# Expert layers: token rows turned first, norm taken in rows, then the choice of experts

### What does this kernel compute?

```python
x = input_features (2048 tokens x 128), already normed by the outer layernorm
assign = argmax(x @ centroids.T)              # 8 experts
disp = onehot(assign) * x
mu, var = disp.mean(-1), disp.var(-1)
xn = (disp - mu) * rsqrt(var + 1e-5) * ln_g[e] + ln_b[e]
y = relu(xn @ W1[e] + b1[e]) @ W2[e] + b2[e]  # 128 -> 512 -> 128
out = disp + y                                # of each token's own expert
```

### Which lines change?

PE turns `M.z` (before the inner norm) into token rows as its first work in the layer, ahead of the gate products. VectorE takes mean and variance of each row with `bn_stats` and `bn_aggr` out of PSUM, ScalarE makes the factor from 128 x 4 values per block, GpSimd the shift, and ScalarE's eviction of the rows applies both. The inner norm's eight products with `mean_w`, its 128 x 512 steps on VectorE and ScalarE, and TensorE's wait for `ln_log` are gone. Semaphores are renumbered and some merged.

```diff
 def pe_moe(M, pe, m):
+    for b in range(NBLK):
+        for t in range(4):
+            o = NB * b + 128 * t
+            last = pe.transpose(bank(M, b)[:, t * D:t * D + D], M.z[:, o:o + 128], M.ident[:])
+        last.then_inc(S.rows_turned, 1)
     for t in range(16):
         last = pe.matmul(gate[:, t, :], M.z[:, t * 128:t * 128 + 128], w.cent[:], start=True, stop=True)
     last.then_inc(S.counted, 1)
-    ln_pe(M, pe, M.z, 4 * m.ln_inner)
     pe.wait_ge(S.pick, PICKS * k + 7)
-    pe.wait_ge(M.s.ln_log, 4 * m.ln_inner + 4)
     pe.matmul(bank(M, 7, E_X), w.below[:], f.mine, start=True, stop=True)
     pe.matmul(bank(M, 7)[:, E_X:2 * E_X], M.mean_w[:], f.mine, start=True, stop=True).then_inc(S.counted, 1)
-    for b in range(NBLK):
-        pe.wait_ge(M.s.ln_out, 4 * m.ln_inner + b + 1)
-        for t in range(4):
-            o = NB * b + 128 * t
-            last = pe.transpose(bank(M, b)[:, t * D:t * D + D], M.xc[:, o:o + 128], M.ident[:])
-        last.then_inc(S.rows_turned, 1)
...
 def act_moe(M, act, m):
-    ln_act(M, act, 4 * m.ln_inner)
+    def scale_rows(b):
+        act.wait_ge(S.shifts, 2 * (NBLK * k + b) + 2)
+        for t in range(4 * b, 4 * b + 4):
+            last = nc.scalar.activation(f.xt[:, t, :], bank(M, b)[:, t % 4 * D:t % 4 * D + D], ACT.Identity,
+                                        bias=f.shift[:, t:t + 1], scale=f.factor[:, t:t + 1])
+        last.then_inc(S.rows_taken, 1)
+
     for b in range(NBLK):
-        act.wait_ge(S.rows_turned, NBLK * k + b + 1)
-        nc.scalar.copy(f.xt[:, 4 * b:4 * b + 4, :].rearrange("p t d -> p (t d)"), bank(M, b)).then_inc(S.rows_taken, 1)
+        r = slice(4 * b, 4 * b + 4)
+        act.wait_ge(S.stats, 2 * (NBLK * k + b) + 2)
+        nc.scalar.activation(f.factor[:, r], f.stats[:, r, 1], ACT.Ln, bias=M.eps[:, 0:1]).then_inc(M.s.ln_log, 1)
+        act.wait_ge(M.s.ln_log, 4 * m.scaled_inner + b + 1)
+        nc.scalar.activation(f.factor[:, r], f.factor[:, r], ACT.Exp, scale=-0.5).then_inc(M.s.ln_factor, 1)
+        if b >= 1:
+            scale_rows(b - 1)
+    scale_rows(NBLK - 1)
...
 def dve_moe(M, dve, m):
+    for b in range(NBLK):
+        dve.wait_ge(S.rows_turned, 2 * NBLK * k + b + 1)
+        for t in range(4 * b, 4 * b + 4):
+            last = nc.vector.bn_stats(f.parts[:, t], bank(M, b)[:, t % 4 * D:t % 4 * D + D])
+        last.then_inc(S.stats, 1)
+        dve.wait_ge(S.stats, 2 * (NBLK * k + b) + 1)
+        for t in range(4 * b, 4 * b + 4):
+            last = nc.vector.bn_aggr(f.stats[:, t], f.parts[:, t])
+        last.then_inc(S.stats, 1)
     dve.wait_ge(S.counted, 2 * k + 1)
     nc.vector.tensor_copy(f.lg, gate).then_inc(S.pick, 1)
-    ln_dve_centre(M, dve, M.z, 4 * m.ln_inner)
...
-    ln_dve_scale(M, dve, M.xc, 4 * m.ln_inner)
 
     dve.wait_ge(S.counted, 2 * k + 2)
...
 def pool_moe(M, pool, m):
+    for b in range(NBLK):
+        r = slice(4 * b, 4 * b + 4)
+        pool.wait_ge(S.stats, 2 * (NBLK * k + b) + 2)
+        nc.gpsimd.tensor_scalar(f.shift[:, r], f.stats[:, r, 0], -1.0, None, ALU.mult).then_inc(S.shifts, 1)
+        pool.wait_ge(M.s.ln_factor, 4 * m.scaled_inner + b + 1)
+        pool.wait_ge(S.shifts, 2 * (NBLK * k + b) + 1)
+        nc.gpsimd.tensor_tensor(f.shift[:, r], f.shift[:, r], f.factor[:, r], ALU.mult).then_inc(S.shifts, 1)
     pool.wait_ge(S.pick, PICKS * (k + 1))
```

More of the change, by code:

```diff
@@ L137, in ln_pe, with ln_act @@
         pe.matmul(bank(M, 4 + k), M.mean_w[:], M.ln_sq[:, k, :], start=True, stop=True).then_inc(s.ln_var, 1)
-def ln_act(M, act, n):
+def ln_act(M, act, n, n_scaled):
     s, nc = M.s, M.nc
@@ L148, in ln_act, with ln_dve @@
         nc.scalar.activation(M.ln_rs[:, k, :], bank(M, 4 + k), ACT.Ln, bias=M.eps[:, 0:1]).then_inc(s.ln_log, 1)
-        act.wait_ge(s.ln_log, n + k + 1)
+        act.wait_ge(s.ln_log, n_scaled + k + 1)
         nc.scalar.activation(M.ln_rs[:, k, :], M.ln_rs[:, k, :], ACT.Exp, scale=-0.5).then_inc(s.ln_factor, 1)
-def ln_dve(M, dve, src, dst, n):
+def ln_dve(M, dve, src, dst, n, n_scaled):
     ln_dve_centre(M, dve, src, n)
-    ln_dve_scale(M, dve, dst, n)
+    ln_dve_scale(M, dve, dst, n_scaled)
 def ln_dve_centre(M, dve, src, n):
@@ L163, in ln_dve_centre, with ln_dve_scale @@
                                 ALU.subtract).then_inc(s.ln_centred, 1)
-def ln_dve_scale(M, dve, dst, n):
+def ln_dve_scale(M, dve, dst, n_scaled):
     s, nc = M.s, M.nc
     for k in range(NBLK):
-        dve.wait_ge(s.ln_factor, n + k + 1)
+        dve.wait_ge(s.ln_factor, n_scaled + k + 1)
         nc.vector.tensor_tensor(dst[:, block_of(k)], M.xc[:, block_of(k)], M.ln_rs[:, k, :],
@@ L278, in pe_stack_step @@
         st.wait(S.normed, u - 1)
-        pe.sem_inc(M.s.pe_waited)
+        pe.sem_inc(M.s.waited)
         for c in range(4):
@@ L659, in pool_stack_tokens @@
     f, nc = stack_buffers(M), M.nc
-    pool.sem_inc(M.s.pool_waited)
+    pool.sem_inc(M.s.waited)
     nc.gpsimd.tensor_copy(f.sh[0:64, buf, WIN:WIN + T], M.z[0:64, bass.ds(tok, T)])
@@ L1332, in moe_buffers @@
                          at=(16, E_X), place=(16,), past=(MOE_TILES, E_X), owner=(MOE_TILES,),
-                         xt=(16, D), xs=(SLOTS, 2, D), xe=(2, MT), hid=(2, 4, MT), y=(2, MT), yt=(2, 2, D),
+                         parts=(16, 6), stats=(16, 2), factor=(16,), shift=(16,), xt=(16, D), xs=(SLOTS, 2, D), xe=(2, MT), hid=(2, 4, MT), y=(2, MT), yt=(2, 2, D),
                          w=(SLOTS, W_ROW)))
@@ L1409, in pe_moe @@
             last = pe.transpose(bank(M, b)[:, t * 128:t * 128 + 128], f.xt[:, 4 * b + t, :], M.ident[:])
-        last.then_inc(S.returned, 1)
+        last.then_inc(S.rows_turned, 1)
 def pe_moe_rows(M, pe, n, i):
@@ L1535, in dve_moe @@
         x, z = M.x[:, block_of(b)], M.z[:, block_of(b)]
-        dve.wait_ge(S.returned, NBLK * k + b + 1)
+        dve.wait_ge(S.rows_turned, NBLK * (2 * k + 1) + b + 1)
         nc.vector.tensor_tensor(z, bank(M, b), z, ALU.add).then_inc(S.residual, 1)
@@ L1575, in pe_program @@
         enter_module(M, pe, m)
-        ln_pe(M, pe, M.x, 4 * m.ln_outer)
-        pe.wait_ge(M.s.ln_out, 4 * m.ln_outer + 4)
+        ln_pe(M, pe, M.x, 4 * m.n)
+        pe.wait_ge(M.s.ln_out, 4 * m.n + 4)
         {"stack": pe_stack, "heads": pe_heads, "single": pe_single, "lead": pe_lead, "moe": pe_moe}[m.kind](M, pe, m)
@@ L1584, in act_program @@
         M.nc.scalar.preload_act_table_set(NAT)
-        ln_act(M, act, 4 * m.ln_outer)
+        ln_act(M, act, 4 * m.n, 4 * m.scaled)
         {"stack": act_stack, "heads": act_heads, "single": act_single, "lead": act_lead, "moe": act_moe}[m.kind](M, act, m)
@@ L1600, in dve_program @@
         enter_module(M, dve, m)
-        ln_dve(M, dve, M.x, M.z, 4 * m.ln_outer)
-        dve.wait_ge(M.s.ln_out, 4 * m.ln_outer + 4)
+        ln_dve(M, dve, M.x, M.z, 4 * m.n, 4 * m.scaled)
+        dve.wait_ge(M.s.ln_out, 4 * m.n + 4)
         {"stack": dve_stack, "heads": dve_heads, "single": dve_single, "lead": dve_lead, "moe": dve_moe}[m.kind](M, dve, m)
@@ L1608, in pool_program @@
         enter_module(M, pool, m)
-        pool.wait_ge(M.s.ln_out, 4 * m.ln_outer + 4)
+        pool.wait_ge(M.s.ln_out, 4 * m.n + 4)
         {"stack": pool_stack, "heads": pool_heads, "single": pool_single, "lead": pool_lead, "moe": pool_moe}[m.kind](M, pool, m)
@@ L1649 @@
 LEAD_SIGNALS = "projected qkv prod reduced step shifted exped att turned at out_projected residual"
-MOE_SIGNALS = """counted pick rows_turned rows_taken scattered loaded_even loaded_odd turned normed first relu second
- y_taken y_turned y_copied stored gathered returned residual"""
+MOE_SIGNALS = """counted pick stats shifts rows_turned rows_taken scattered loaded_even loaded_odd turned normed first relu second
+ y_taken y_turned y_copied stored gathered residual"""
 SHARED_SIGNALS = """const_loaded later_loaded ident_cast stored ln_mean ln_centred ln_squared
- ln_var ln_log ln_factor ln_out pool_waited pe_waited"""
+ ln_var ln_log ln_factor ln_out waited"""
 MODULES = ("causal", "stack", "single", "stack", "lead", "moe", "binary", "moe")
@@ L1720, in hybrid_program @@
             m = Parts()
-            m.n, m.name, m.ln_outer, m.k, m.binary = n, name, norms, calls.get(name, 0), name == "binary"
+            m.n, m.name, m.scaled, m.k, m.binary = n, name, norms, calls.get(name, 0), name == "binary"
             norms += 1
@@ L1728, in hybrid_program @@
                 M.mo = M.mo if m.k else signals(sem, "moe", MOE_SIGNALS)
-                m.kind, m.end, m.ln_inner = "moe", (M.mo.residual, 2 * NBLK * (m.k + 1)), norms
+                m.kind, m.end, m.scaled_inner = "moe", (M.mo.residual, 2 * NBLK * (m.k + 1)), norms
                 norms += 1
```

### What does the profiler show before the change?

The page is one execution under the profiler, slowest core; times in us unless marked ns, Lnnn a source line. Parts: engine busy times, 40 slices in busy tenths (PEclk is TensorE's granted clock), DMA queues, the critical chain, the costliest instruction groups (busy, mean ns, idle before and its releaser), DMA issues.

```text
span 4336.7 us, 165585 instructions
## 1 busy us (share of the span) xinstructions
PE 3894.4 (90%) x69444; PEld 2738.0 (63%) x69444; DVE 2742.2 (63%) x4939; ACT 2681.3 (62%) x5560; POOL 3002.4 (69%) x1858
## 2 busy tenths in 40 slices
PE   7989999999999999977999999999999998365975
PEld 5556667666676767645667676667676764153645
DVE  5566666667676667635766666766676764623751
ACT  5657667676666767644666676766667664133752
POOL 0088888888888888815888888888888884611011
PEclk9999999999999999989999999999999998577987
DMA  2033433434334344312333343433433431030004
GB/s 69 2 84 92 114 95 97 110 93 109 98 98 108 93 105 104 94 40 51 96 103 102 93 111 95 108 102 94 109 97 100 107 92 48 0 107 25 2 12 128
DMA packets 349776, 367.27 MB, mean 85 GB/s; under 512 B 58737, under 2 KB 285298, under 8 KB 348786
## 3 DMA queue, kind: packets, MB, share of 16 engines
q1 hardware_dynamic: 338834, 348.59, 31.0%
q0 software_dynamic: 2048, 4.20, 0.3%
q10 hardware_dynamic: 8160, 3.93, 0.3%
HBM read 246.79 MB, written 109.71 MB: 82 GB/s over the span
## 4 chain that ended last, share of the span: by engine, by line
PE 39%; DVE 4%; ACT 3%; issue 3%; POOL 2%; DMA 1%; POOLq 0%; DVEq 0%; ACTq 0%
PE banks L326 6%; PE banks L354 4%; PE banks L367 4%; PE banks L414 3%; PE banks L458 3%; PE banks L310 3%; PE banks L293 2%; PE banks L399 2%; PE banks L384 2%; PE banks L452 1%; ACT arena L994 1%; PE banks L1380 1%; PE banks L1400 1%; DVE arena L617 1%; PE banks L921 1%
## 5 line engine op out<-in xcount | busy, mean ns | idle before, releaser
L688 POOL TENSOR_TENSOR arena<-arena 128x512 f32<-128x512 f32 x768 | 959.5, 1271 | 390.3 <-DVE arena L617 251.1
L693 POOL TENSOR_TENSOR arena<-arena 128x1024 f32<-128x1024 f32 x384 | 905.8, 2359 | 30.1
L690 POOL TENSOR_TENSOR arena<-arena 128x1024 f32<-128x1024 f32 x384 | 908.0, 2364 | 0.0
L617 DVE SCALAR_TENSOR_TENSOR arena<-arena,banks 128x512 f32<-128x512 f32 x768 | 493.6, 684 | 509.6 <-ACT arena L500 502.1
L326 PE MATMUL banks<-w_qk,arena 128*128 128x512 f32 x1536 | 733.4, 600 | 16.3 <-DVE arena L717 10.6
L468 ACT COPY arena<-banks 128x512 f32<-128x512 f32 x384 | 224.2, 584 | 647.1 <-PE banks L414 646.9
L610 DVE TENSOR_REDUCE arena<-arena 128x8 f32<-128x512 f32 x768 | 487.2, 670 | 81.7 <-ACT arena L484 81.4
L484 ACT ACTIVATE arena<-banks 128x512 f32<-128x512 f32 x768 | 441.4, 593 | 64.5 <-PE banks L326 50.1
L326 PEld LDWEIGHTS banks<-w_qk,arena 128*128 128x128 f32 x1536 | 276.1, 193 | 271.3 <-issue 271.3
L414 PE MATMUL banks<-ident,arena 128*128 128x128 f32 x3072 | 422.0, 281 | 19.8 <-POOL arena L693 19.7
L584 DVE TENSOR_REDUCE arena<-banks 128x8 f32<-128x512 f32 x384 | 264.1, 688 | 212.0 <-PE banks L310 210.7
(11 more groups left out here) (217 smaller groups left out, 6508.4 us busy)
## 6 DMA issues: line engine op xcount, KB each, us to landing
v_rows<-arena SPq DMA_DIRECT2D x1536, 64.0 KB
arena<-v_rows SPq DMA_DIRECT2D x768, 128.0 KB, 2.7
arena<-v_rows SPq DMA_DIRECT2D x768, 112.0 KB, 2.5
arena<-in_moe_w SPq DMA_DIRECT2D x30, 515.5 KB, 3.8
w_qk<-in_stack_qk SPq DMA_DIRECT2D x48, 256.0 KB, 3.0
w_v<-in_stack_v SPq DMA_DIRECT2D x48, 128.0 KB, 3.4
w_o<-in_stack_o SPq DMA_DIRECT2D x12, 512.0 KB
w_w<-in_stack_w SPq DMA_DIRECT2D x12, 341.0 KB, 3.1
```

Source lines behind the costliest of these rows:

```text
L617: last = nc.vector.scalar_tensor_tensor(qn[:, :, tile], rn, 1e12, bank(M, tile).rearrange("p (h q d) -> p h q d", h=GH, q=2), ALU.min, ALU ...
L688: nc.gpsimd.tensor_tensor(f.sined[:, :, :, half, :], x[:, :, :, 1 - half, :], sines[:, :, mine].unsqueeze(1).to_broadcast([D, GH, 4, DH // ...
L690: nc.gpsimd.tensor_tensor(rot, x.rearrange("p h t a d -> p h t (a d)"), cosines.unsqueeze(1).to_broadcast([D, GH, 4, DH]), ALU.mult).then_ ...
L693: nc.gpsimd.tensor_tensor(rot, rot, f.sined.rearrange("p h t a d -> p h t (a d)"), ALU.add).then_inc(S.rotated, 1)
```

### How long did it take before?

| | |
|---|---|
| median of 3 runs | 4341.39 us (4337.73 to 4346.81) |
| profiled execution | 4338.75 us, span of its profile 4336.7 us |
| granted TensorE clock, mean | 0.956 |
| busy share PE / DVE / ACT / POOL | 90% / 63% / 62% / 69% |
| expert layers in the span | 3795 to 3950 us and 4180 to 4337 us |
| TensorE's granted clock, 3795 to 3831 us / 4180 to 4213.5 us | 0.76 / 0.85 |

### What was predicted before the run?

In both expert layers the stretch from the first gate product to the places, for which the 16 indirect writes wait, sets the end. Gains of 4.8 and 6.1 us give 4341.4 - 10.9 = 4330.5 us, range 4323 to 4338.

### Faster or slower?

| | before | after |
|---|---|---|
| median | 4341.65 us (8 runs: seven from 4337.21 to 4346.81, one of 5558.94) | 4326.81 us (8 runs, 4324.17 to 4329.18) |
| profiled execution | 4338.75 us | 4327.9 us |
| span of its profile | 4336.7 us | 4326.1 us |
| granted TensorE clock, mean | 0.956 | 0.954 |

The account below looks back on a forecast made before the run.

Parts of the forecast that it names:

- the stretch to the places: Expert layers, first gate product until VectorE has the places: sets the end, 20.8 and 22.5 us falling to 16.0 and 16.4.
- the gate products: TensorE in the expert layers, after the turns: 5.44 us in the second layer, 5.89 us in the first.
- VectorE's 32 statistics instructions: VectorE in each expert layer, beside the turns and the gate products: done at about 7 to 8 us, before the logits.
- the logits: Result of the gate products in each expert layer: there 8.8 us (second) and 9.3 us (first) after the start.
- The rival of dear statistics: VectorE, expert layers: 0.7 us per statistics instruction, layers lose 9.6 and 8.0 us, kernel about 4359 us; slower given 0.05.
- ScalarE's 16 evictions of the rows: ScalarE in each expert layer: off the path, 9.3 us even at 0.58 us each, ending near 13 us.
- the turns: TensorE turning the rows first in each expert layer: 3.38 us if the clock is low.

### Why was the prediction right, and which of its terms was off?

- **The cause.** The gain of 14.8 us (4341.65 to 4326.81 us) is the inner norm leaving the way from the layer's start to the places, for which the 16 indirect writes wait. With the inner norm left out of the kernel before, and nothing reordered, the time fell by 17.8 us to 4323.94 us. The changed kernel still computes the norm and keeps all but 3 us of that. The prediction had the stretch to the places set the end of both layers, and the inner norm leave it; this step held.
- **The statistics hide under the gate products.** The prediction had VectorE's 32 statistics instructions done 7 to 8 us after the start and ahead of the logits. They ended at 5.6 us in both layers: four `bn_stats` on 128x128 took 0.86 to 0.89 us, four `bn_aggr` 0.38. In the second layer, where the logits came at 5.7 us, only 0.17 us was to spare. There two errors of the prediction cancelled: statistics that ended at 7 to 8 us would have held up the copy of the logits. With each `bn_stats` issued twice, in one run, that layer's stretch grew by 2.85 us and the first layer's did not. With the norm in rows but in the old order, statistics behind the running sums, the kernel took 4333.32 us, 6.5 more than the changed one. So of the gain, 8.3 us were there with the new form of the norm alone (1.25 of them GpSimd's earlier start, as below), and 6.5 came with the order that covers it. The rival of dear statistics, 0.7 us each, was off by a factor of over three for `bn_stats` and seven for `bn_aggr`.
- **The evictions are off the path.** The prediction had ScalarE's 16 evictions of the rows end near 13 us, ahead of the places. They ended 10.2 us after the start in both layers, 6.2 and 2.8 us ahead of the first indirect write.
- **The term that was mis-sized.** The prediction took the turns at 3.38 us and the gate products at 5.89 and 5.44 us, as they had run in the kernel before, and so had the logits at 9.3 and 8.8 us. The first layer had them at 9.13 us, and that is partly luck: the turns took 2.47 us and the gate products 6.6. The second had them at 5.75 us, since the turns ran at a granted clock of 1.00 (2.4 GHz) and took 1.97 us instead of 3.38, and the gate products ran at 0.91 and took 3.9 us instead of 5.44. That made the second layer's gain 8.1 us instead of 4.8. With four more products in TensorE's 3.7 us of idle time ahead of the turns, in one run, both layers had nearly this clock (1.00 and then 0.87 and 0.82) and the short stretch of 12.9 and 13.1 us. Without them the clock fell about 1.3 us after the turns began in the first layer and about 5 us after in the second (from the mean of 0.77 over 2.47 us, and of 0.91 over the 3.91 us that followed 1.81 at 1.00). What decides between the two isn't settled by these runs: TensorE had been idle for 3.69 us ahead of the turns in both layers, and in the run with doubled statistics it was again the first at the low clock and the second mostly at the full one. The Trainium skill, "TensorE: Matmul & The Clock Gate", section "Part 1: The HAM clock gate", calls the number of products that a start at the low clock takes "run-variable". The traces agree in that the time varies: the eight product instructions that open the module after the first expert layer took 5.41 us before (granted clock 0.68) and 6.75 us after (0.54).
- **A term that was missing.** From the places to the first indirect write took 0.97 and 0.87 us before, 0.30 and 0.29 after, 1.25 us in both layers together. The prediction left that wait as it was. It stayed at 0.97 and 0.88 us with the inner norm left out; what shortens it was not isolated.
- **The sum.** 6.4 + 8.1 + 1.25 = 15.7 us by the traces, against 10.9 forecast and 14.8 measured. Of the 4.8 us between forecast and trace, 3.3 are the second layer's, nearly all by its clock, and 1.25 GpSimd's start. The six other modules differed by +6.5 us between the two profiled executions, so the spans alone (10.6 us apart) would have seemed to confirm the forecast to 0.3 us for the wrong reason.

### What carries over to other kernels?

Look for what a serial engine does between two events that gate the next stage, and move what the gate doesn't need to where that engine waits for another; here 4.9 us of VectorE's work per layer went under TensorE's turns and gate products, and the logits' copy never waited for it. With the tokens in rows, the statistics of this norm were 32 small instructions on VectorE, in place of eight 512-column products on TensorE and 512-wide passes on VectorE and ScalarE; even with nothing to cover them, the kernel was 8.3 us faster than before. When a change moves a burst of TensorE work behind a wait, price it at both clock levels and let the range hold both; in the one run that kept TensorE busy through the wait, both layers had the full clock for the turns and most of the gate products, but one run doesn't show that it always does.

### What did the runs show of the hardware?

- GpSimd's first indirect write started 0.87 to 0.97 us after the places in the four layers where GpSimd had been idle for 36 us or more (the kernel before, and the one without the inner norm), and 0.29 to 0.30 us after in the eight layers of the changed kernel and its three variants, where it had run small instructions 1.3 to 8.7 us before. The last eviction isn't what the later ones waited for: in the second layer of the kernel before it had ended 1.2 us ahead of the places. The cause was not isolated.
- The granted clock fell to half while TensorE was busy without a gap: during the turns in the first layer of the changed kernel, where it then stayed at 0.50 through 6.62 of 6.63 us busy on 128x8 products, and during those products in the second. With four more 512-column products ahead of the turns it fell as well, but only after most of the 128x8 products. The same 32 product instructions cost 3.9 to 7.0 us in these runs, by where under them the clock fell. The Trainium skill, "TensorE: Matmul & The Clock Gate", section "Why this matters for your kernels", advises against idle gaps between bursts; the one run with those four products in the gap agrees, by 3.2 us in the first layer, but the second layer of the changed kernel, after the same gap of 3.69 us, had the full clock for 5 us without them.
- A module with the same code differed by up to 3.7 us between two executions: the first attention module behind a stack took 72.5 us in the changed kernel's, at a mean granted clock of 0.84, and 68.8 us at 0.90 in that of the changed kernel with the old order put back. A difference of some microseconds in a program of 4.3 ms is read in its own stretch, not off the span.
